# Base rows as (D + deviation) * xn, with the mean carried through the scan

## Chip, cores and metric

One NeuronCore of a Trainium2 chip runs the whole program. The metric is the device time of one execution in microseconds (us). Five engines work side by side: TensorE (PE; its weight loads are listed as PEld), VectorE (DVE), ScalarE (ACT), GpSimd (POOL) and SyncE (SP), which only issues transfers. They meet at semaphores.

## What is computed

The input `u` has 16 sequences of 512 tokens with 256 values each. The program layer-normalises it and adds a state-space layer and a routed mixture of eight experts. Cut to what matters here:

```python
x  = u                                     # (16, 512, 256)
xn = (x - mean) / sqrt(var + 1e-5)         # over the last axis
# state-space layer: 64 states, one decay per state
Bu = einsum('bld,nd->bln', xn, B_w)
h[t] = sigmoid(log_lambda) * h[t-1] + Bu[t]      # written as an FFT convolution
y  = einsum('bln,dn->bld', h, C_w) + D * xn
# mixture: 8 affinities per token, expert and capacity mask, two matrices with gelu
out = x + y + ffn(xn)
```

The part `x + y`, without the mixture, is called the base rows below.

## The kernel before

**Two stages.** The first goes over the 16 sequences ("batches", `b`), 512 tokens at a time. A batch sits as 128 partitions by four pieces of 256 values (`q` = 0 to 3), in two buffers in the region `area`: `xu_(b)` holds `x`, `xn_(b)` the normalised rows. The second stage, which the change doesn't touch, gathers tokens by expert and runs the two expert matrices, 39 tiles of 256 tokens. Between them is a short stretch that ranks affinities and builds index lists.

**The order is written by hand**: each engine has its own program in the source, and the engines meet only at the semaphores named in it. Per batch, in the first stage:

- DVE, in this order: `add_y(b-2)` (L1030) adds the state output from PSUM to the base rows; at even `b`, `rstd_of` (L1014 to L1018) turns the root of the variance of two later batches into the reciprocal deviation by a Newton step, five small instructions on 128x8 values, the last of which raises `rstd_ok`; `moments(b+4)` (L997) and, at odd `b`, `variance` (L1004, L1006); the scan `states(b)` (L1024), which runs the recurrence over the 512 tokens straight out of PSUM; `weight_scales` (L1034 to L1038), which takes a bound from PE and makes a scale for one block of expert weights; and `low_part` (L1053), which writes the low half of a weight block.
- ACT: `deviation` (L554, the root), `turned(b+1)` (L568), `normal(b+2)` (L560), which writes `xn` and raises `xn_ok`, then `high_part` (L582) and `weight_sum` (L573) of expert weights.
- PE: `turn(b+1)` (L726, eight 128x128 transposes of `xn`), `states_in(b)` (L744, the product with `B_w` and the router weights), `routed(b-1)` (L750), `states_out(b-1)` (L758, the product with `C_w`, after `add_y(b-2)` has emptied its PSUM tile) and `bound` (L772).
- POOL: two passes over the four pieces: L405 writes `dxn = xn * D`, L409 adds it to `xu` in place. `dx_ok` counts the passes; `add_y(b)` waits for the second one of its batch.

After the last batch PE runs two `zero_row`s (L801) and then `routed(15)`, for which DVE waits at L1163 to form the affinities.

Tiles of the rows below: `work` holds `dxn`, `xn` turned round, the states and small statistics; `ps_bu` the scan's input; `ps_y` the state output; `ps_t` turned rows; `bwt` the turned `B_w` and router weights; `ct` the turned `C_w`; `lam` the decays; `ring` weights as loaded.

Of the kernel before, what the change touches and what calls it, by code (L numbers as in the profile page):

```python
# [11 lines left out]
P = 128  # L12


def moe_ssm_kernel(nc, u, log_lambda, B_w, C_w, D_w, waff, W1, b1, W2, b2, threshold, out, xn_dram, base_dram, num_dram):
# [13 lines left out]
    UW = K * F  # L29
    NE = N + E  # L30
    QD = Q * D
# [21 lines left out]
    with ExitStack() as ctx:  # L53
        def sb(name, cols, dt=F32, rows=P):
            return ctx.enter_context(nc.sbuf_tensor(name, [rows, cols], dt))
# [37 lines left out]

        h_act = sb("h_act", 4 * E)
        inv_out = sb("inv_out", E)
# [4 lines left out]
        end9 = sb("end9", E + 1)  # L100
        tile_expert = sb("tile_expert", NT, I32)
        idx_x = sb("idx_x", 8, I32)
# [65 lines left out]
        stats = aff[:, 0:T * 6]  # L168
        mv, ve, nmr, newt = a_rows[:, 0:2 * T], a_rows[:, 2 * T:3 * T], a_rows[:, 3 * T:4 * T], a_rows[:, 4 * T:5 * T]
        junk = g_bc[:, 0:UW // 2].bitcast(F16)  # L170
        b1_all = g_bc[:, UW // 2:UW // 2 + E * P]
# [13 lines left out]
        st_b = ring[0:N, o:o + D]  # L185
        st_c = ring[:, o + D:o + D + K * N].rearrange("p (k n) -> p k n", k=K)
        st_w = ring[0:E, o + 2 * D:o + 3 * D]
# [18 lines left out]
        def psum(name, cols):  # L206
# [19 lines left out]
            "w_in0", "w_in1", "w_in2", "w_in3", "w_late0", "w_late1",  # L226
            "ve_ok", "std", "rstd_ok", "xn_ok", "xt_ok", "xt_out", "bu_ok", "scan_ok", "num_ok", "y_ok", "dx_ok", "base_ok",
            "xn_out0", "xn_out1", "xn_out2", "xn_out3", "xn_out4", "xn_out5", "xn_out6", "xn_out7",
# [138 lines left out]
        def _(pool):  # L367
# [3 lines left out]
            def link(ins):  # L371
# [5 lines left out]
                                 pattern=[[-1, P]], channel_multiplier=1))  # L377
            link(g.memset(lam[:, 3:4], 0.0))
            g.memset(ones[:], 1.0).then_inc(s["consts"], 1)
            pool.wait_ge(s["consts"], 1)  # L380
# [18 lines left out]
            for b in range(B):  # L399

                pool.wait_ge(s["xn_ok"], b + 1)
                wait(pool, s["dx_ok"], 2 * b)
                pieces = [slice(q * D, (q + 1) * D) for q in range(Q)]
                for x in pieces:
                    last = g.tensor_tensor(dxn[:, x], xn_(b)[:, x], d_bc[:], ALU.mult)  # L405
                last.then_inc(s["dx_ok"], 1)
                pool.wait_ge(s["dx_ok"], 2 * b + 1)
                for x in pieces:
                    last = g.tensor_tensor(xu_(b)[:, x], xu_(b)[:, x], dxn[:, x], ALU.add)  # L409
                last.then_inc(s["dx_ok"], 1)  # L410
# [128 lines left out]
        def _(act):  # L539
# [3 lines left out]
            act.dma_start(st_w, waff).then_inc(s["p_early"], 16)  # L543
            act.dma_start(st_c, C_w.rearrange("(k p) n -> p k n", p=P)).then_inc(s["p_early"], 16)
            act.dma_start(lam[0:N, 0:1], log_lambda).then_inc(s["p_early"], 16)
            act.dma_start(d_bc[:, :], D_w.partition_broadcast(P)).then_inc(s["p_late"], 16)
# [47 lines left out]
            act.wait_ge(s["p_early"], 4 * 16)  # L594
            a.activation(lam[0:N, 1:2], lam[0:N, 0:1], ACT.Exp, scale=-1.0).then_inc(s["lam_exp"], 1)
            for b in range(B):
# [22 lines left out]
            a.activation(signs, aff, ACT.Copy, accum_out=small[:, 16:17]).then_inc(s["affsum_ok"], 1)  # L619
            act.wait_ge(s["rows_t"], 1)  # L620
            a.copy(a_rows, ps_t[:, 0:S]).then_inc(s["rows_ok"], 1)
            act.wait_ge(s["aff_t"], 1)
            a.activation(small[:, 20:21], ps_num[:, AFF_AT:AFF_AT + 1], ACT.Exp, scale=-1.0 / (TOKENS * E), bias=thr_bc[:, :]).then_inc(s["exp_ok"], 1)
            a.activation(small[:, 62:63], lam_c, ACT.Gelu)
            act.wait_ge(s["dx_ok"], 2 * B)
            weight_sum(EARLY, junk_late)
# [89 lines left out]
        def _(pe):  # L716
# [17 lines left out]
            for k in range(K):  # L734
                t.transpose(ps_bu1[0:N, 128 + k * P:128 + (k + 1) * P], st_c[:, k, :], ident[:])
            for k in range(K):
# [3 lines left out]
            def states_in(b):  # L740
                pe.wait_ge(s["xt_out"], K * (b + 1))
                wait(pe, s["scan_ok"], b - 1)
                for k in range(K):
                    last = t.matmul(ps_bu[b % 2][0:NE, :], bwk[:, k, :], xnt[b % 2][:, k, :], start=(k == 0), stop=(k == K - 1))  # L744
                last.then_inc(s["bu_ok"], 1)

            def routed(b):
                pe.wait_ge(s["scan_ok"], b + 1)
                for q in range(Q):
                    last = t.transpose(ps_num[:, q * P + b * E:q * P + (b + 1) * E], every_q(hs[b % 2][N:NE, :], q),  # L750
                                       ident[N:NE, N:NE])
                last.then_inc(s["num_ok"], 1)

            def states_out(b):
                pe.wait_ge(s["scan_ok"], b + 1)
                wait(pe, s["base_ok"], b)
                for q in range(Q):
                    last = t.matmul(ps_y[:, q * D:(q + 1) * D], every_q(hs[b % 2][0:N, :], q), ct[0:N, :],  # L758
                                    start=True, stop=True)
                last.then_inc(s["y_ok"], 1)  # L760
# [215 lines left out]
        def _(dve):  # L976
# [32 lines left out]
            def rstd_of(i):  # L1009
                c0, c1 = 2 * i * Q, (2 * i + 2) * Q  # L1010
                r_, v_, n_ = rstd[:, c0:c1], ve[:, c0:c1], newt[:, c0:c1]
                dve.wait_ge(s["ve_ok"], i + 1)
                dve.wait_ge(s["std"], i + 1)
                link(v.reciprocal(r_, r_))  # L1014
                link(v.scalar_tensor_tensor(out=n_, in0=r_, scalar=-0.5, in1=r_, op0=ALU.mult, op1=ALU.mult))
                link(v.tensor_tensor(n_, n_, v_, ALU.mult))
                link(v.scalar_tensor_tensor(out=r_, in0=n_, scalar=1.5, in1=r_, op0=ALU.add, op1=ALU.mult))
                v.scalar_tensor_tensor(out=nmr[:, c0:c1], in0=mv[:, 2 * c0:2 * c1].rearrange("p (t m) -> p t m", m=2)[:, :, 0],  # L1018
                                       scalar=-1.0, in1=r_, op0=ALU.mult, op1=ALU.mult).then_inc(s["rstd_ok"], 1)

            def states(b):
# [59 lines left out]
            dve.wait_ge(s["pe_const"], 1)  # L1081
            v.tensor_copy(bwk[:, :, 0:N], ps_bu1[:, 0:K * N].rearrange("p (k n) -> p k n", k=K))
            v.tensor_copy(ct[0:N, :], ps_bu1[0:N, 128:128 + D])
            link(v.tensor_copy(bwk[:, :, N:NE], ps_bu1[:, 384:384 + K * E].rearrange("p (k n) -> p k n", k=K)))
            v.tensor_tensor(watsq.rearrange("p (k n) -> p k n", k=K), bwk[:, :, N:NE], bwk[:, :, N:NE], ALU.mult).then_inc(s["dve_const"], 1)
            dve.wait_ge(s["lam_exp"], 1)
            dve.wait_ge(s["consts"], 1)
            link(v.tensor_scalar(lam[0:N, 2:3], lam[0:N, 1:2], 1.0, None, ALU.add))
            link(v.reciprocal(lam[0:N, 3:4], lam[0:N, 2:3]))

# [420 lines left out]
```

## Time and profile before

| | |
|---|---|
| three runs | 634.14, 632.66, 630.95 us (median 632.66) |
| profiled execution, first to last instruction | 632.1 us |
| busy in it: PE / DVE / ACT / POOL | 580.8 / 431.0 / 432.6 / 460.8 us |
| 16 us to 149.9 us: PE / DVE / ACT / POOL | 114.75 / 116.97 / 95.64 / 110.88 us |

The second line is one execution with the hardware profiler on; no other time of that execution is at hand than its span, and the runs' median is 0.56 us above it. Busy time is the union of an engine's instructions. The last row is the loop over the 16 batches, from the first product to the affinities: no engine is busy throughout, so its length is set by waits of the engines on one another.

### The profile page before, as it was taken

To read this page: it belongs to the slowest core of one execution; us is meant where nothing else is said; L and a number is where in the kernel's file an instruction comes from. 1 tells how busy PE (TensorE), PEld (TensorE's weight loads), DVE (VectorE), ACT (ScalarE), POOL (GpSimd) and SP (SyncE) were. 2 spreads that over 40 slices of the span, in tenths; PEclk is the share of its full clock that TensorE was granted. 3 is DMA by queue.
4 is the path that set the end of the run, shared out by engine and by line. 5 is a ranking of instruction groups with operands and counts; after the bars stand their busy time and mean duration, and the time that the engine had idled before them with its cause. 6 is when DMAs were issued, how large, how long until landed. Compare 5 with 4: busy or idle time off the path is not lost.

```text
span 632.1 us, 16452 instructions
## 1 busy us (share of the span) xinstructions
PE 580.8 (92%) x4597; PEld 492.8 (78%) x4598; DVE 431.0 (68%) x831; ACT 432.6 (68%) x783; POOL 460.8 (73%) x618
## 2 busy tenths in 40 slices
PE   2987868989889999999999999999999999999992
PEld 1555545657678998989898898989898898989882
DVE  5789998987988989885655555645555555646554
ACT  4877677845978977886766767575766667575750
POOL 1999887971055434888878788888888888888855
PEclk9979778879799999999999999999999999999997
DMA  8993865736321314512222212122212212111110
GB/s 310 412 391 138 267 221 182 239 157 228 111 91 40 101 35 121 182 53 69 70 80 77 77 54 58 52 72 73 68 45 59 75 45 66 57 58 34 52 45 31
DMA packets 33588, 72.63 MB, mean 115 GB/s; under 512 B 6520, under 2 KB 19089, under 8 KB 33553
## 3 DMA queue, kind: packets, MB, share of 16 engines
q1 hardware_dynamic: 21488, 46.67, 20.9%
q0 software_dynamic: 11232, 25.20, 13.1%
q10 hardware_dynamic: 832, 0.31, 0.2%
q8 instruction: 19, 0.31, 0.2%
q14 instruction: 17, 0.13, 0.1%
HBM read 50.64 MB, written 27.00 MB: 123 GB/s over the span
## 4 chain that ended last, share of the span: by engine, by line
PE 75%; DVE 10%; issue 6%; ACT 5%; DMA 2%; POOL 1%; DVEq 0%; ACTq 0%; SPq 0%; POOLq 0%
PE ps_bu L919 10%; PE ps_bu L920 10%; PE ps_bu L921 10%; PE ps_t L890 5%; PE ps_t L892 5%; PE ps_t L891 5%; PE ps_y L892 5%; PE ps_y L890 5%; PE ps_y L891 5%; PE ps_bu L744 3%; ACT area L560 2%; PE ps_t L726 2%; PE ps_y L758 2%; PE ps_num L872 1%; PE ps_t L801 1%
## 5 line engine op out<-in xcount | busy, mean ns | idle before, releaser
L1364 DVE SCALAR_TENSOR_TENSOR ring<-ring,h_scale 128x512 f16<-128x512 f32 x156 | 115.9, 751 | 138.3 <-ACT ring L686 137.5
L919 PE MATMUL ps_bu<-area,ring 128*128 x616 | 167.9, 273 | 0.3 <-issue 0.3
L920 PE MATMUL ps_bu<-area,ring 128*128 x616 | 167.9, 273 | 0.0
L921 PE MATMUL ps_bu<-area,ring 128*128 x616 | 167.9, 273 | 0.0
L686 ACT ACTIVATE ring<-ring,h_act 128x512 f16<-128x512 f32 x144 | 104.0, 722 | 27.1 <-ACT ring L678 27.1
L494 POOL DMA_INDIRECT out<-ring,idx_b x74 | 94.7, 1280 | 17.3 <-issue 12.4
L456 POOL DMA_INDIRECT work<-xn_rows,idx_x x70 | 86.9, 1241 | 24.8 <-issue 24.2
L678 ACT ACTIVATE ring<-ps_t,b1t,inv_in 128x256 f32<-128x256 f32 x156 | 78.6, 556 | 33.2 <-PE ps_t L892 27.9
L504 POOL DMA_INDIRECT work<-base_rows,idx_b x74 | 79.2, 1070 | 17.1 <-issue 15.7
L890 PE MATMUL ps_t<-work,area 128*128 128x256 f16 x312 | 85.1, 273 | 1.7 <-ACT work L588 1.7
L892 PE MATMUL ps_t<-work,area 128*128 128x256 f16 x312 | 85.0, 273 | 0.0
L892 PE MATMUL ps_y<-work,area 128*128 128x256 f16 x312 | 85.0, 273 | 0.0
L891 PE MATMUL ps_t<-work,area 128*128 128x256 f16 x312 | 85.0, 273 | 0.0
L890 PE MATMUL ps_y<-work,area 128*128 128x256 f16 x312 | 85.0, 273 | 0.0
L891 PE MATMUL ps_y<-work,area 128*128 128x256 f16 x312 | 85.0, 273 | 0.0
L396 POOL TENSOR_TENSOR small<-ones 128x1 f32<-128x1 f32 x153 | 51.5, 336 | 42.1 <-DVE ring L1395 12.8
L678 ACT ACTIVATE ring<-ps_y,b1t,inv_in 128x256 f32<-128x256 f32 x156 | 78.1, 552 | 0.0
L405 POOL TENSOR_TENSOR work<-area,d_bc 128x256 f32<-128x256 f32 x64 | 61.3, 989 | 22.0 <-DMA thr_bc<-L_ffn_affinity_threshold 11.8
L919 PEld LDWEIGHTS ps_bu<-area,ring 128*128 128x128 f16 x616 | 60.3, 98 | 7.5 <-issue 0.6
L920 PEld LDWEIGHTS ps_bu<-area,ring 128*128 128x128 f16 x616 | 60.3, 98 | 7.0
L921 PEld LDWEIGHTS ps_bu<-area,ring 128*128 128x128 f16 x616 | 60.3, 98 | 6.9
L409 POOL TENSOR_TENSOR area<-area,work 128x256 f32<-128x256 f32 x64 | 49.6, 802 | 1.3
(289 smaller groups left out, 1074.3 us busy)
## 6 DMA issues: line engine op xcount, KB each, us to landing
ring<-L_ffn_W SPq DMA_DIRECT2D x14, 1024.0 KB, 6.4
xn_rows<-area SPq DMA_DIRECT2D x8, 1024.0 KB, 8.6
base_rows<-area SPq DMA_DIRECT2D x8, 1024.0 KB, 7.2
area<-L_attn_u SPq DMA_DIRECT2D x7, 1024.0 KB, 19.1
work<-L_ffn_W SPq DMA_DIRECT2D x3, 1024.0 KB, 5.8
area<-L_ffn_W SPq DMA_DIRECT2D x3, 1024.0 KB, 5.4
work<-base_rows,idx_b POOLq DMA_INDIRECT x74, 2.8
out<-ring,idx_b POOLq DMA_INDIRECT x74
```

The costliest lines, as they stand in the source:

```text
L456: g.indirect_dma_start(out=xg[r % 2][:, h * D:(h + 1) * D], out_offset=None, in_=xn_dram, in_offset=bass.IndirectOffsetOnAxis(ap=idx_all[: ...
L494: g.indirect_dma_start(out=out_rows, out_offset=bass.IndirectOffsetOnAxis(ap=(idx_x if ending(t_out) else idx_b)[:, 2 * ro + h:2 * ro + h ...
L504: g.indirect_dma_start(out=bg[rb % 2][:, h * D:(h + 1) * D], out_offset=None, in_=base_dram, in_offset=bass.IndirectOffsetOnAxis(ap=idx_b[ ...
L678: ins = a.activation(h32[:, c * W:(c + 1) * W], ps_h[qt][:, c % CQ * W:(c % CQ + 1) * W], ACT.Gelu, bias=b1t[:, bass.ds(e * C + c, 1)], sc ...
L686: a.activation(hhi[p][:, cs], h32[:, cs], ACT.Copy, scale=h_act[:, bass.ds(e * 4 + qt, 1)]).then_inc(s["f_hhi"], 1)
L890: t.matmul(dst, wh, xhi[p][:, k, :], start=(k == 0), stop=False)
L891: t.matmul(dst, wh, xlo[p][:, k, :], start=False, stop=False)
L892: last = t.matmul(dst, wl, xhi[p][:, k, :], start=False, stop=(k == K - 1))
L919: t.matmul(dst, hh, wh, start=(c == 0), stop=False)
L920: t.matmul(dst, hh, wl, start=False, stop=False)
L921: last = t.matmul(dst, hl, wh, start=False, stop=(c == C - 1))
L1364: v.scalar_tensor_tensor(out=hlo[p][:, cs], in0=h32[:, cs], scalar=h_scale[:, bass.ds(e, 1)], in1=hhi[p][:, cs], op0=ALU.mult, op1=ALU.sub ...
```

## The change

`x` equals `xn * sqrt(var + eps) + mean`, so `x + D * xn` is `(D + deviation) * xn + mean`. The change computes the base rows that way:

- DVE's `rstd_of` gets a sixth small instruction, `dev = rstd * (var + eps)`, after the one that raises `rstd_ok`.
- POOL's first pass writes `D + dev` for a piece: one tensor and one value per partition go in. It waits for `dev`, no longer for `xn`. The second pass multiplies it by `xn` into `xu`.
- The mean takes a row of its own. PE transposes the 128 means of each piece into row 0 of `ps_bu` (four transposes per batch behind `states_in`). The scan runs over 104 rows in place of 72, with a decay of 0 in row 0; the states are rows 1 to 64, the router rows begin at 96. `ct` has a row of ones, so that `states_out` (65 rows deep) adds the mean.
- Three small memsets come onto POOL at the start and one onto DVE; ACT waits for POOL's last pass before it copies the router rows (their tile now holds `dev`), where it used to wait three instructions later. Two small tiles move into `bwt`'s room.

```diff
-    NE = N + E
+    NB = N + 1
+    AT = 96
+    NE = AT + E
...
+            link(g.memset(lam[0:1, 0:1], 0.0))
+            link(g.memset(bwt[:, :], 0.0))
+            link(g.memset(st_c[:, :, 0:1], 1.0))
...
-                pool.wait_ge(s["xn_ok"], b + 1)
+                pool.wait_ge(s["dev_ok"], b // 2 + 1)
                 wait(pool, s["dx_ok"], 2 * b)
...
-                for x in pieces:
-                    last = g.tensor_tensor(dxn[:, x], xn_(b)[:, x], d_bc[:], ALU.mult)
+                for q, x in enumerate(pieces):
+                    last = g.tensor_scalar(dxn[:, x], d_bc[:], dev[:, b * Q + q:b * Q + q + 1], 1.0, ALU.add, ALU.mult)
                 last.then_inc(s["dx_ok"], 1)
+                pool.wait_ge(s["xn_ok"], b + 1)
                 pool.wait_ge(s["dx_ok"], 2 * b + 1)
                 for x in pieces:
-                    last = g.tensor_tensor(xu_(b)[:, x], xu_(b)[:, x], dxn[:, x], ALU.add)
+                    last = g.tensor_tensor(xu_(b)[:, x], xn_(b)[:, x], dxn[:, x], ALU.mult)
...
+            act.wait_ge(s["dx_ok"], 2 * B)
             a.copy(a_rows, ps_t[:, 0:S]).then_inc(s["rows_ok"], 1)
...
-            act.wait_ge(s["dx_ok"], 2 * B)
...
                 for k in range(K):
-                    last = t.matmul(ps_bu[b % 2][0:NE, :], bwk[:, k, :], xnt[b % 2][:, k, :], start=(k == 0), stop=(k == K - 1))
+                    t.matmul(ps_bu[b % 2][0:NE, :], bwk[:, k, :], xnt[b % 2][:, k, :], start=(k == 0), stop=(k == K - 1))
+                for q in range(Q):
+                    last = t.transpose(every_q(ps_bu[b % 2][0:1, :], q), mv[:, 2 * (b * Q + q):2 * (b * Q + q) + 1], ident[:])
                 last.then_inc(s["bu_ok"], 1)
...
-                    last = t.matmul(ps_y[:, q * D:(q + 1) * D], every_q(hs[b % 2][0:N, :], q), ct[0:N, :],
+                    last = t.matmul(ps_y[:, q * D:(q + 1) * D], every_q(hs[b % 2][0:NB, :], q), ct[0:NB, :],
...
+                v.tensor_tensor(dev[:, c0:c1], r_, v_, ALU.mult).then_inc(s["dev_ok"], 1)
...
+            link(v.memset(lam[0:1, 3:4], 0.0))
```

On POOL, the first batch of its loop and the start of the next read, before the change, (in brackets the semaphores that an instruction waits for):

```order
L405 TENSOR_TENSOR work<-area,d_bc 128x256 [waits xn_ok,p_late]
L405 TENSOR_TENSOR work<-area,d_bc 128x256 x3
L409 TENSOR_TENSOR area<-area,work 128x256 [waits dx_ok]
L409 TENSOR_TENSOR area<-area,work 128x256 x3
L405 TENSOR_TENSOR work<-area,d_bc 128x256 [waits dx_ok,xn_ok]
```

The same place in the changed program:

```order
L411 TENSOR_SCALAR work<-d_bc,work 128x256 [waits dev_ok,p_late]
L411 TENSOR_SCALAR work<-d_bc,work 128x256 x3
L416 TENSOR_TENSOR area<-area,work 128x256 [waits dx_ok,xn_ok]
L416 TENSOR_TENSOR area<-area,work 128x256 x3
L411 TENSOR_SCALAR work<-d_bc,work 128x256 [waits dx_ok,dev_ok]
```

The wait for `xn` has moved from the first pass to the second, and the first has become a pass with one tensor.

On PE, one batch in the middle of the loop, before:

```order
L726 MATMUL ps_t<-ident,area 128x128 x8
L744 MATMUL ps_bu<-work,bwt 72x512 x2
L750 MATMUL ps_num<-ident,work 128x8 x4
L758 MATMUL ps_y<-ct,work 128x256 x4
L772 MATMUL ps_g<-ident,wsum 128x128
```

And in the changed program:

```order
L734 MATMUL ps_t<-ident,area 128x128 x8
L752 MATMUL ps_bu<-work,bwt 104x512 x2
L754 MATMUL ps_bu<-ident,work 1x128 x4
L760 MATMUL ps_num<-ident,work 128x8 x4
L768 MATMUL ps_y<-ct,work 128x256 x4
L782 MATMUL ps_g<-ident,wsum 128x128
```

Four transposes stand ahead of `routed`, `states_out` and `bound`.

On DVE, at `rstd_of` with the instructions around it (an even batch early in the loop), before:

```order
L1030 TENSOR_TENSOR area<-ps_y,area 128x1024
L1014 RECIPROCAL rstd<-rstd 128x8
L1015 SCALAR_TENSOR_TENSOR work<-rstd 128x8
L1016 TENSOR_TENSOR work<-work 128x8
L1017 SCALAR_TENSOR_TENSOR rstd<-work,rstd 128x8
L1018 SCALAR_TENSOR_TENSOR work<-work,rstd 128x8
L997 BN_STATS work<-area 128x6 x4
```

And in the changed program:

```order
L1041 TENSOR_TENSOR area<-ps_y,area 128x1024
L1024 RECIPROCAL rstd<-rstd 128x8
L1025 SCALAR_TENSOR_TENSOR work<-rstd 128x8
L1026 TENSOR_TENSOR work<-work 128x8
L1027 SCALAR_TENSOR_TENSOR rstd<-work,rstd 128x8
L1028 SCALAR_TENSOR_TENSOR work<-work,rstd 128x8
L1030 TENSOR_TENSOR work<-rstd,work 128x8
L1007 BN_STATS work<-area 128x6 x4
```

The new instruction (L1030 of the changed file) stands ahead of the next batch's moments and scan.

## Rows read from the trace of the kernel before

**Rows 1.** Two stretches: length; busy us of PE, PEld, DVE, ACT, POOL; granted clock; DMA.

```profile
16.00:149.90 133.90, 114.75 (x423) 76.52 (x423) 116.97 (x262) 95.64 (x138) 110.88 (x128) 0.85 0.68 241
183.40:632.10 448.70, 433.69 (x3993) 389.58 (x3991) 274.44 (x462) 302.52 (x563) 341.21 (x460) 0.99 0.22 66
```

**Rows 2.** The chain that ended last, 16 to 150 us: start, duration, what.

```profile
18.02 3.41 PE ps_bu L744 x4
...
37.70 3.41 PE ps_bu L744 x4
...
66.28 1.58 ACT area L560 x3
...
67.90 1.97 PE ps_t L726 x8
69.87 3.12 PE ps_bu L744 x4
...
73.56 2.17 PE ps_y L758 x8
...
76.19 0.30 DVE wmax L1034
...
121.41 2.96 PE ps_bu L744 x4
...
135.43 3.62 PE ps_bu L744 x4
```

**Rows 3.** Waits, 16 to 150 us: total us, times, longest us.

```profile
PE ps_y L758 <- DVE area L1030: 10.2, 6, 2.1
...
POOL work L405 <- ACT area L560: 8.9, 6, 3.7
```

**Rows 4.** DVE's `rstd_of`, groups by line, 45 to 120 us: busy us, mean ns.

```profile
L1018 DVE SCALAR_TENSOR_TENSOR work<-work,rstd 128x8 f32<-128x8 f32 x5 | 2.7, 538 | 0.2
L1017 DVE SCALAR_TENSOR_TENSOR rstd<-work,rstd 128x8 f32<-128x8 f32 x5 | 2.2, 443 | 0.2
L1016 DVE TENSOR_TENSOR work<-work 128x8 f32<-128x8 f32 x5 | 2.2, 438 | 0.2
L1015 DVE SCALAR_TENSOR_TENSOR work<-rstd 128x8 f32<-128x8 f32 x5 | 1.3, 258 | 0.2
```

**Rows 5.** The same line over the whole span: duration ns, minimum/median/maximum.

```profile
L1016 DVE TENSOR_TENSOR work<-work x8: 166/606/649, 9.0 to 116.2; 128x8 f32<-128x8 f32 x8
```

**Rows 6.** POOL, in order of time, 62 to 84 us.

```profile
63.63 2.77 POOL L409 TENSOR_TENSOR area<-area,work 128x256 f32<-128x256 f32 x4
...
73.14 2.77 POOL L409 TENSOR_TENSOR area<-area,work 128x256 f32<-128x256 f32 x4
...
80.97 2.77 POOL L409 TENSOR_TENSOR area<-area,work 128x256 f32<-128x256 f32 x4
```

**Rows 7.** POOL groups, 0 to 183 us: busy us, mean ns, idle before.

```profile
L405 POOL TENSOR_TENSOR work<-area,d_bc 128x256 f32<-128x256 f32 x64 | 61.3, 989 | 22.0 <-DMA thr_bc<-L_ffn_affinity_threshold 11.8 <-ACT area L560 8.9
...
L433 POOL TENSOR_SCALAR work<-work,small 128x512 f32<-128x512 f32 x1 | 0.7, 686 | 0.0
```

**Rows 8.** ACT, in order of time, 55 to 75 us.

```profile
55.43 2.08 ACT L560 ACTIVATE area<-area,work,rstd 128x256 f32<-128x256 f32 x4
...
72.48 2.08 ACT L560 ACTIVATE area<-area,work,rstd 128x256 f32<-128x256 f32 x4
```

**Rows 9.** TensorE in three short stretches: busy us, granted clock, DMA.

```profile
41.10:43.80 2.70, 2.70 (x14) 0.86 1.01 394
...
73.00:75.70 2.70, 2.70 (x13) 1.00 0.94 291
...
139.00:140.30 1.30, 1.30 (x8) 0.50 0.00 0
```

**Rows 10.** PE, in order of time, 43 to 51 us.

```profile
43.79 0.49 PE L772 MATMUL ps_g<-ident,wsum 128*128 128x128 f32 x2
44.12 1.04 PE L726 MATMUL ps_t<-ident,area 128*128 128x128 f32 x8
```

More of the change, by code:

```diff
@@ L92, in moe_ssm_kernel @@
         h_scale = sb("h_scale", E)
-        h_act = sb("h_act", 4 * E)
+        h_act = part(bwt, NT + 1, 4 * E)
         inv_out = sb("inv_out", E)
@@ L100, in moe_ssm_kernel @@
         end9 = sb("end9", E + 1)
-        tile_expert = sb("tile_expert", NT, I32)
+        tile_expert = part(bwt, 0, NT).bitcast(I32)
         idx_x = sb("idx_x", 8, I32)
@@ L169, in moe_ssm_kernel @@
         mv, ve, nmr, newt = a_rows[:, 0:2 * T], a_rows[:, 2 * T:3 * T], a_rows[:, 3 * T:4 * T], a_rows[:, 4 * T:5 * T]
+        dev = a_rows[:, 5 * T:6 * T]
         junk = g_bc[:, 0:UW // 2].bitcast(F16)
@@ L185, in moe_ssm_kernel @@
         st_b = ring[0:N, o:o + D]
-        st_c = ring[:, o + D:o + D + K * N].rearrange("p (k n) -> p k n", k=K)
+        st_c = ring[:, o + D:o + D + K * NB].rearrange("p (k n) -> p k n", k=K)
         st_w = ring[0:E, o + 2 * D:o + 3 * D]
@@ L226, in moe_ssm_kernel @@
             "w_in0", "w_in1", "w_in2", "w_in3", "w_late0", "w_late1",
-            "ve_ok", "std", "rstd_ok", "xn_ok", "xt_ok", "xt_out", "bu_ok", "scan_ok", "num_ok", "y_ok", "dx_ok", "base_ok",
+            "ve_ok", "std", "rstd_ok", "dev_ok", "xn_ok", "xt_ok", "xt_out", "bu_ok", "scan_ok", "num_ok", "y_ok", "dx_ok", "base_ok",
             "xn_out0", "xn_out1", "xn_out2", "xn_out3", "xn_out4", "xn_out5", "xn_out6", "xn_out7",
@@ L543, in _ @@
             act.dma_start(st_w, waff).then_inc(s["p_early"], 16)
-            act.dma_start(st_c, C_w.rearrange("(k p) n -> p k n", p=P)).then_inc(s["p_early"], 16)
-            act.dma_start(lam[0:N, 0:1], log_lambda).then_inc(s["p_early"], 16)
+            act.dma_start(st_c[:, :, 1:NB], C_w.rearrange("(k p) n -> p k n", p=P)).then_inc(s["p_early"], 16)
+            act.dma_start(lam[1:NB, 0:1], log_lambda).then_inc(s["p_early"], 16)
             act.dma_start(d_bc[:, :], D_w.partition_broadcast(P)).then_inc(s["p_late"], 16)
@@ L594, in _ @@
             act.wait_ge(s["p_early"], 4 * 16)
-            a.activation(lam[0:N, 1:2], lam[0:N, 0:1], ACT.Exp, scale=-1.0).then_inc(s["lam_exp"], 1)
+            act.wait_ge(s["consts"], 1)
+            a.activation(lam[0:NB, 1:2], lam[0:NB, 0:1], ACT.Exp, scale=-1.0).then_inc(s["lam_exp"], 1)
             for b in range(B):
@@ L734, in _ @@
             for k in range(K):
-                t.transpose(ps_bu1[0:N, 128 + k * P:128 + (k + 1) * P], st_c[:, k, :], ident[:])
+                t.transpose(ps_bu1[0:NB, 128 + k * P:128 + (k + 1) * P], st_c[:, k, :], ident[:])
             for k in range(K):
@@ L749, in routed @@
                 for q in range(Q):
-                    last = t.transpose(ps_num[:, q * P + b * E:q * P + (b + 1) * E], every_q(hs[b % 2][N:NE, :], q),
-                                       ident[N:NE, N:NE])
+                    last = t.transpose(ps_num[:, q * P + b * E:q * P + (b + 1) * E], every_q(hs[b % 2][AT:NE, :], q),
+                                       ident[AT:NE, AT:NE])
                 last.then_inc(s["num_ok"], 1)
@@ L1081, in _ @@
             dve.wait_ge(s["pe_const"], 1)
[L1082 to L1085, printed above, removed]
+            dve.wait_ge(s["consts"], 1)
+            v.tensor_copy(bwk[:, :, 1:NB], ps_bu1[:, 0:K * N].rearrange("p (k n) -> p k n", k=K))
+            v.tensor_copy(ct[0:NB, :], ps_bu1[0:NB, 128:128 + D])
+            link(v.tensor_copy(bwk[:, :, AT:NE], ps_bu1[:, 384:384 + K * E].rearrange("p (k n) -> p k n", k=K)))
+            v.tensor_tensor(watsq.rearrange("p (k n) -> p k n", k=K), bwk[:, :, AT:NE], bwk[:, :, AT:NE], ALU.mult).then_inc(s["dve_const"], 1)
             dve.wait_ge(s["lam_exp"], 1)
-            dve.wait_ge(s["consts"], 1)
-            link(v.tensor_scalar(lam[0:N, 2:3], lam[0:N, 1:2], 1.0, None, ALU.add))
-            link(v.reciprocal(lam[0:N, 3:4], lam[0:N, 2:3]))
+            link(v.tensor_scalar(lam[0:NB, 2:3], lam[0:NB, 1:2], 1.0, None, ALU.add))
+            link(v.reciprocal(lam[0:NB, 3:4], lam[0:NB, 2:3]))
+            link(v.memset(lam[0:1, 3:4], 0.0))
             def setup():
```

## The prediction

> **What bounds the kernel now.** I read the page first, then the busy time by stretches, the chain that ended last, the waits, and last the instructions of DVE and POOL around the waits. The page gives PE 92% of the span. That is the second stage: from 183.4 us on PE is busy 433.69 of 448.70 us at a granted clock of 0.99 [rows 1], and the change puts nothing there. What it touches is the loop from 16 to 149.9 us, where PE, DVE, ACT and POOL are busy 114.75, 116.97, 95.64 and 110.88 of 133.90 us [rows 1]: four engines that are all nearly full, and none quite. So the question is what the waits hang on.
>
> POOL, which the change is about, is not waited for: of its own idle time 8.9 us stand before the first pass, until ACT has written `xn` [rows 3], and no row has an engine waiting for POOL's sums. It runs ahead of `add_y`. A shorter POOL loop is by itself worth nothing.
>
> The chain runs round the others once per two batches. Read from 66.28 us: ACT's `normal`, PE's `turn` at 67.90, `states_in` at 69.87, `states_out` at 73.56, DVE's `weight_scales` at 76.19 [rows 2]. From there it goes over the weight work and `add_y` to the next `rstd_of`, and back to `normal`. `rstd_of` is thus a link of it. `states_in` is on the chain five times, at 18.02, 37.70, 69.87, 121.41 and 135.43 us [rows 2].
>
> POOL does touch the chain in one way. An instruction of `rstd_of` on 128x8 values takes 166 ns at its fastest and 606 ns in the median [rows 5]. The slow ones stand beside a POOL pass: the calls at 63 and 81 us fall into second passes at 63.63 and 80.97 us [rows 6], whose pieces take 2.77 / 4 = 0.69 us each. DVE waits for a piece to end, then gets its turn.
>
> The Trainium skill ("SBUF — State Buffer", section "Who interferes with whom") says that a DVE instruction with two SBUF inputs contends with a GpSimd instruction that reads SBUF, which holds the port for its whole length. The trace agrees, 166 ns against 606. By that rule the new first pass, which still reads one tensor, is no free neighbour either: the relief must come from POOL being elsewhere in time.
>
> **The change part by part.**
>
> *POOL.* The nearest row for a pass with one tensor is L433: 686 ns for 512 values [rows 7]. For 256 it lies between half of that, 0.34 us, and all of it. I take 0.42, near the half, as only a fixed part doesn't shrink. A batch is then 4 x 0.42 + 2.77 = 4.45 us in place of 2 x 2.77 = 5.54. What counts more is that the first pass runs ahead of `xn`, so that POOL is done 2.77 us after `xn` is written, where both passes used to follow.
>
> *What this does to `rstd_of`.* The five calls between 45 and 120 us spend 5 x (538 + 443 + 438 + 258) ns = 8.39 us in their four two-input instructions [rows 4]; twenty undisturbed ones take 20 x 0.166 = 3.32 [rows 5]. The excess is 5.07 us, all on the chain. Does it go? ACT finishes `xn` of the odd batches ahead of the calls at 63 and 81 us at 55.43 + 2.08 = 57.51 and 72.48 + 2.08 = 74.56 us [rows 8]. POOL's second pass then ends 2.77 us later; DVE's own instructions interrupt a batch by 4 x (0.989 - 0.69) = 1.2 us on average [rows 6, 7]. That is 61.5 and 78.5 us, 2 and 3 us before the calls. I count the whole 5.07 as gone. Two earlier calls I leave as they are: POOL starts at about 16 us in both programs, after 11.8 us of waiting for its constants [rows 7], and works off a backlog there. If they went as well, the gain were 5.07 x 7 / 5 = 7.1. If the second pass still meets the calls, it is 0.
>
> *The four transposes per batch.* Priced by `turn`'s: eight in 1.04 us at full clock [rows 10], eight in 1.97 at half [rows 2], so four cost 0.52 or 0.98 us. They stand ahead of `routed`, `states_out` and `bound`, and lengthen the chain where `states_in` is on it. The granted clock just behind it is 0.86 at 41.1 us, 1.00 at 73.0 and 0.50 at 139.0 [rows 9]. I take 0.75 at 18.02 and 37.70, 0.52 at 69.87 and 121.41 (a `states_in` of 2.96 there, much like the 3.12), and 0.98 at 135.43: 3.5 us. Bounds are 5 x 0.52 = 2.6 and 5 x 0.98 = 4.9. In six more batches PE waits 10.2 us in all for `add_y` behind it [rows 3], 1.7 each, which covers them. In the last five, DVE's own moments and scan cover them; without that cover they cost up to 4.9 more.
>
> *The sixth instruction of `rstd_of`.* It comes after `rstd_ok`, so ACT, PE and the chain through them don't wait for it. Queued behind it are moments and scan. 0.17 us [rows 5], say 0.2 with the gap, at some three places where DVE itself carries the chain on: 0.6; bounds 0 and 7 x 0.2 = 1.4.
>
> *Costed at nothing.* The memsets, under POOL's 11.8 us of waiting [rows 7]; if they outlasted it, POOL's start would slip. The wider scan and product: both run over 512 columns, whatever the rows; the nearest row, `states_in` with 72 columns of weights, loads them beside the products. ACT's earlier wait for POOL's last pass: POOL has long finished when ACT gets there, and finishes earlier now. The later wait for `xn`: POOL has slack, 8.9 us [rows 3].
>
> *Sum.* -5.07 + 3.5 + 0.6 = -1.0 us. Against the span of 632.1 that is 631.1; the three runs' median is 632.66, 0.56 above the span, so I forecast 631.7. What a measurement here can tell from no change is about 0.5%, 3.2 us: under 629.5 is faster, over 635.8 slower. The forecast is no change. Its own range, with the gain between 3 and 7 us and the costs between 2.6 and 6, is 628.5 to 635.5.
>
> **The rivals.**
>
> *Faster: the lock was most of it.* The early calls gain too (7.1 us), the transposes run at full clock (2.6), the sixth instruction hides: -4.5, 628.2 us. For it: every slow `rstd_of` stands beside POOL, and a shorter backlog early on helps. Against it: the early passes run back to back until POOL has caught up. Chance 0.29.
>
> *Slower: PE becomes the bound.* What DVE gains, PE gives back, because the cover of the five batches whose transposes lie under DVE's work shrinks as that work shrinks. Ten batches at half clock cost 9.8 us, less 5.07, plus 0.6: +5.3, 638.0 us. It decides from 0.77 us each in ten batches (7.7 = 5.07 - 0.6 + 3.2). For it: PE's granted clock is 0.85 in the loop, and PE is as full as DVE [rows 1]. Against it: the stretches behind `states_in` at 73.0 us run at 1.00 [rows 9]. Chance 0.25.
>
> The Trainium skill ("TensorE: Matmul & The Clock Gate", "Part 4: PE-mode transpose") says that transposes don't bring the faster clock about. No row here shows that; by it the five places would cost 4.9, and the sum would be +0.4.
>
> *The relief isn't there.* The pass with one tensor takes as long as that with two, 0.69 us a piece. POOL's batch stays at 5.54 us, but its end is still set by the second pass behind `xn`, so `rstd_of` gains all the same except in the early part. This ends near the forecast, and is part of its chance.
>
> **How the numbers follow.** No change 0.46, faster 0.29, slower 0.25. The range reaches to a little beyond the faster case and nearly to the slower one: 627 to 637.5.
>
> **What would show it.** In the changed profile: POOL's first pass at about 0.42 us a piece, and idle time in front of the second, until ACT; the four instructions of `rstd_of` near 0.17 us from 45 us on; the five `states_in` places longer by 0.5 to 1 us; PE's wait for `add_y` well under 10.2 us; the stretch to DVE's affinities (L1163) ending within 3 us of 149.9. I am wrong if `rstd_of` stays stretched, if the pass with one tensor costs much more than 0.69, or if PE's clock in the loop moves clearly from 0.85 either way.

## The result: 1.25% faster, where no change was forecast

The changed kernel takes 625.77 us (median of four runs, 623.82 to 626.37), the kernel before 633.4 beside it (630.95 to 634.74). The ratio is 0.9875, 95% interval 0.9851 to 0.9899: 7.9 us less, 6.4 to 9.4. The forecast was 631.7, its range 627 to 637.5; the time lies under both.

**Where it comes from.** In the profiled executions the affinities stand at 149.86 us before (L1163) and at 142.44 after (L1175); from there to the end it is 482.2 us before and 482.2 after. All of it is gained in the loop. Two stretches of the changed kernel, with the columns of [rows 1]:

```profile
16.00:142.40 126.40, 111.24 (x487) 80.05 (x487) 111.40 (x269) 95.77 (x137) 87.79 (x128) 0.92 0.70 257
...
176.00:624.60 448.60, 433.69 (x3992) 389.51 (x3991) 274.64 (x462) 302.41 (x563) 341.69 (x460) 0.99 0.22 66
```

POOL's work falls from 110.88 to 87.79 us, and TensorE's granted clock rises from 0.85 to 0.92. The second stage is the same to a few hundredths.

POOL's passes in the changed kernel (groups by line; busy us, mean ns, idle before), to be held against [rows 7]:

```profile
L416 POOL TENSOR_TENSOR area<-area,work 128x256 f32<-128x256 f32 x64 | 55.1, 894 | 3.5 <-ACT area L567 1.8
L411 POOL TENSOR_SCALAR work<-d_bc,work 128x256 f32<-128x256 f32 x64 | 32.7, 531 | 28.2 <-DVE work L1030 13.4 <-DMA thr_bc<-L_ffn_affinity_threshold 12.7 <-POOL area L416 2.1
```

With DVE's interruptions in it, a piece of the first pass takes 531 ns on average in place of 989, and POOL now sits idle 13.4 us in front of it for DVE's `dev`: it runs ahead of the loop.

What `rstd_of` has beside it, in order of time (start, us; in brackets the idle time before, and what ended it). First three of POOL's passes:

```profile
17.66 1.85 POOL L411 TENSOR_SCALAR work<-d_bc,work 128x256 f32<-128x256 f32 x4 [12.69 <-DMA thr_bc<-L_ffn_affinity_threshold]
...
44.81 2.78 POOL L416 TENSOR_TENSOR area<-area,work 128x256 f32<-128x256 f32 x4
...
64.45 4.92 POOL L411 TENSOR_SCALAR work<-d_bc,work 128x256 f32<-128x256 f32 x4 [4.84 <-DVE work L1030]
```

Then instructions of the three calls on DVE that go with them:

```profile
18.18 0.43 DVE L1026 TENSOR_TENSOR work<-work 128x8 f32<-128x8 f32 x1
...
44.82 0.74 DVE L1026 TENSOR_TENSOR work<-work 128x8 f32<-128x8 f32 x1
45.60 0.65 DVE L1027 SCALAR_TENSOR_TENSOR rstd<-work,rstd 128x8 f32<-128x8 f32 x1
...
63.70 0.17 DVE L1026 TENSOR_TENSOR work<-work 128x8 f32<-128x8 f32 x1
63.90 0.17 DVE L1027 SCALAR_TENSOR_TENSOR rstd<-work,rstd 128x8 f32<-128x8 f32 x1
```

The call at 63 us is undisturbed: POOL had ended its pass and waits for this call. So are those that follow, but for one instruction of 0.60 us at 78.8. The three earlier calls are not, since POOL still works off its backlog there. Beside a piece of the shorter first pass a DVE instruction of these calls takes up to 0.43 us in place of 0.17, beside one of the second 0.60 to 0.76.

The four two-input instructions of all seven calls in the loop, in the kernel before, 16 to 149 us (groups by line; busy us, mean ns):

```profile
L1016 DVE TENSOR_TENSOR work<-work 128x8 f32<-128x8 f32 x7 | 3.5, 498 | 0.2
L1018 DVE SCALAR_TENSOR_TENSOR work<-work,rstd 128x8 f32<-128x8 f32 x7 | 3.4, 491 | 0.2
L1017 DVE SCALAR_TENSOR_TENSOR rstd<-work,rstd 128x8 f32<-128x8 f32 x7 | 3.0, 433 | 0.2
...
L1015 DVE SCALAR_TENSOR_TENSOR work<-rstd 128x8 f32<-128x8 f32 x7 | 1.8, 256 | 0.2
```

and in the changed kernel, 16 to 142 us:

```profile
L1025 DVE SCALAR_TENSOR_TENSOR work<-rstd 128x8 f32<-128x8 f32 x7 | 2.3, 328 | 0.2
L1028 DVE SCALAR_TENSOR_TENSOR work<-work,rstd 128x8 f32<-128x8 f32 x7 | 2.2, 308 | 0.2
L1027 DVE SCALAR_TENSOR_TENSOR rstd<-work,rstd 128x8 f32<-128x8 f32 x7 | 2.1, 306 | 0.2
L1026 DVE TENSOR_TENSOR work<-work 128x8 f32<-128x8 f32 x7 | 2.0, 287 | 0.2
```

Undisturbed they would be 28 x 0.166 = 4.65 us. So the stretch, which is what they take beyond that, is 7 x (498 + 491 + 433 + 256) ns - 4.65 = 7.1 us before and 8.6 - 4.65 = 4.0 after.

The transposes, and the end of the loop on the chain that ended last, of the changed kernel (start, us, what):

```profile
111.89 0.44 PE ps_bu L754 x4
...
133.49 0.44 PE ps_bu L754 x4
133.93 0.57 PE ps_num L760 x4
134.50 0.42 PE ps_g L782 x2
134.91 6.91 PE ps_t L811 x32
```

and of the kernel before:

```profile
140.35 8.90 PE ps_t L801 x32
```

Four transposes are 0.44 us on the chain. Behind them the 32 products of the zero rows take 6.91 us in place of 8.90, because the first of them ran at half clock before. These 2 us aren't POOL's alone: `e16_old_passes` below has 6.91 us here too, and hardly a gain.

PE's wait for `add_y` and ACT's for `rstd_of`, 16 to 142.4 us (total us, times, longest us), as in [rows 3]:

```profile
ACT area L567 <- DVE work L1028: 9.5, 7, 3.1
...
PE ps_y L768 <- DVE area L1041: 8.9, 6, 1.7
```

ACT's wait in the kernel before, 16 to 150 us:

```profile
ACT area L560 <- DVE work L1018: 15.0, 7, 5.3
```

It has gone from 15.0 to 9.5 us. PE's wait has hardly moved from 10.2.

### The profile page after: what moved, and what is told of

Its sections match the earlier page's. It is cut to its first block, busy times and chain, and to the rows that moved or that the text cites. A ratio compares the mean times of both kernels' runs of the same rounds, so it can differ in the third digit from the quotient of the medians.

```text
span 624.6 us, 16610 instructions
## 1 busy us (share of the span) xinstructions
PE 577.1 (92%) x4661; PEld 496.5 (79%) x4662; DVE 425.9 (68%) x840; ACT 432.8 (69%) x783; POOL 438.7 (70%) x621
## 4 chain that ended last, share of the span: by engine, by line
PE 72%; ACT 7%; DVE 7%; issue 5%; DMA 3%; SPq 3%; POOL 2%; ACTq 0%; DVEq 0%; POOLq 0%
PE ps_bu L929 10%; PE ps_bu L931 10%; PE ps_bu L930 10%; PE ps_t L900 5%; PE ps_t L902 5%; PE ps_t L901 5%; PE ps_y L900 5%; PE ps_y L902 5%; PE ps_y L901 5%; DMA xn_rows<-area 3%; ACT work L646 3%; SPq L286 2%; PE ps_y L768 2%; PE ps_bu L752 1%; PE ps_g L882 1%
## 5 line engine op out<-in xcount | busy, mean ns | idle before, releaser
L694 ACT ACTIVATE ring<-ring,bwt 128x512 f16<-128x512 f32 x144 | 103.9, 722 | 27.5 <-ACT ring L686 27.5
L402 POOL TENSOR_TENSOR small<-ones 128x1 f32<-128x1 f32 x153 | 52.8, 345 | 41.5 <-DVE ring L1407 12.5
L416 POOL TENSOR_TENSOR area<-area,work 128x256 f32<-128x256 f32 x64 | 55.1, 894 | 3.5 <-ACT area L567 1.8
L411 POOL TENSOR_SCALAR work<-d_bc,work 128x256 f32<-128x256 f32 x64 | 32.7, 531 | 28.2 <-DVE work L1030 13.4
```

The source lines that it names most:

```text
L694: a.activation(hhi[p][:, cs], h32[:, cs], ACT.Copy, scale=h_act[:, bass.ds(e * 4 + qt, 1)]).then_inc(s["f_hhi"], 1)
```

## The experiments

Two theories stood after the result. **Relief:** DVE's calls lose their stretch by POOL, that is worth more than was counted, and the transposes cost less. **Clock:** the added transposes raise TensorE's clock in the loop, and that is the gain. All ratios are to the kernel before on the same chip, in five rounds; a hundredth of the ratio is 6.3 us.

### The two parts apart

`e1_transposes_alone`: the kernel before, with four transposes per batch whose result the product overwrites.

```diff
             def states_in(b):
...
+                for q in range(Q):
+                    t.transpose(every_q(ps_bu[b % 2][0:1, :], q), mv[:, 2 * (b * Q + q):2 * (b * Q + q) + 1], ident[:])
                 for k in range(K):
```

> The kernel before, with only the four mean transposes per batch added on PE (their row is overwritten by the product that follows, so the output doesn't change). Filler theory (the transposes keep TensorE busy, its granted clock in the loop rises from 0.85 towards 0.92 as in the changed kernel, and that pays for them): 0 to 4 us faster than before, clock 0.89 or more from 16 to 150 us. Relief theory (the gain comes from POOL being out of DVE's way, the transposes only cost): 2 to 5 us slower than before, clock 0.83 to 0.87.

Measured 1.0001 (0.9982 to 1.0019): 0.0 us, -1.1 to +1.2. `states_in` in the kernel before, 16 to 138 us (group by line; busy us, mean ns):

```profile
L744 PE MATMUL ps_bu<-work,bwt 128*72 128x512 f32 x64 | 39.7, 754 | 0.0
```

The same and the transposes ahead of it, in this kernel:

```profile
L746 PE MATMUL ps_bu<-work,bwt 128*72 128x512 f32 x64 | 33.9, 658 | 0.0
...
L744 PE MATMUL ps_bu<-ident,work 128*1 128x128 f32 x64 | 11.4, 310 | 0.0
```

The whole stretch, columns as in [rows 1], in the kernel before:

```profile
16.00:138.00 122.00, 102.93 (x381) 67.47 (x381) 108.54 (x250) 92.15 (x135) 110.40 (x128) 0.86 0.72 259
```

and in this kernel:

```profile
16.00:138.00 122.00, 107.24 (x458) 73.16 (x459) 110.08 (x252) 91.97 (x135) 111.00 (x128) 0.92 0.72 261
```

The transposes take 11.4 us of PE, the clock goes from 0.86 to 0.92, and the products behind them get 5.8 us shorter. That cost and return cancel is the likely reading; the two were not measured apart. The clock of this execution is the highest of its kernel: over the whole span it is 0.973, where all twelve average 0.961 and those of the kernel before 0.955. The clock rises and no time is gained, so the clock theory falls as the cause of the gain, and the prediction's price falls too.

`e2_no_transposes`: the changed kernel without them (the mean is left out).

```diff
-                for q in range(Q):
-                    last = t.transpose(every_q(ps_bu[b % 2][0:1, :], q), mv[:, 2 * (b * Q + q):2 * (b * Q + q) + 1], ident[:])
```

> The changed kernel without the four mean transposes per batch (the mean is missing from the base rows). Filler theory: the clock in the loop falls back to about 0.85 and the gain shrinks to 3 to 5 us over the kernel before (ratio near 0.994). Relief theory: the clock stays near 0.92 and the gain grows by the transposes' 2 to 4 us, to 10 to 12 us (ratio near 0.983).

Measured 0.9875 (0.9853 to 0.9898), the changed kernel's own ratio, at a loop clock of 0.87. Neither theory had this: the clock falls, and the gain neither shrinks nor grows.

`e8_transposes_twice`: the changed kernel with each group of four issued twice.

```diff
+                for q in range(Q):
+                    t.transpose(every_q(ps_bu[b % 2][0:1, :], q), mv[:, 2 * (b * Q + q):2 * (b * Q + q) + 1], ident[:])
```

> The changed kernel with the four mean transposes made twice per batch (once more ahead of the product, overwritten by it). Filler theory as the first runs leave it (transposes cost what they return in clock): within 2 us of the changed kernel, clock from 16 us to the affinities at 0.92 or more. Cost theory (0.5 to 0.6 us on the chain at some five places, no return): 2.5 to 3 us slower than the changed kernel, clock as it was.

Measured 0.9879 (0.9863 to 0.9895). The loop clock of the profiled execution is 0.89, where the clock theory had 0.92 or more; over the whole span that execution has 0.965, the other three 0.976 to 0.979. None, four and eight transposes per batch give one time.

`e16_old_passes`: the changed kernel with POOL's two passes as they were.

```diff
-                pool.wait_ge(s["dev_ok"], b // 2 + 1)
+                pool.wait_ge(s["xn_ok"], b + 1)
...
-                    last = g.tensor_scalar(dxn[:, x], d_bc[:], dev[:, b * Q + q:b * Q + q + 1], 1.0, ALU.add, ALU.mult)
+                    last = g.tensor_tensor(dxn[:, x], xn_(b)[:, x], d_bc[:], ALU.mult)
...
-                    last = g.tensor_tensor(xu_(b)[:, x], xn_(b)[:, x], dxn[:, x], ALU.mult)
+                    last = g.tensor_tensor(xu_(b)[:, x], xu_(b)[:, x], dxn[:, x], ALU.add)
```

> The changed kernel with GpSimd's two passes as they were (first xn * D behind xn, then added to x); everything else of the change stays: the sixth instruction of rstd_of, the 104 rows of the scan, the four transposes, the moved wait of ACT. It adds the mean a second time to the base rows. If the whole gain comes from GpSimd's passes, 1.000, or 1 to 2 us slower through the sixth instruction, 1.000 to 1.003. If the rest of the change brings time of its own (the changed kernel is 7.9 us faster with some 4.4 us less stretch in DVE's small instructions), 2 to 4 us faster: 0.994 to 0.997.

Measured 0.9988 (0.9972 to 1.0005): everything but the passes is worth -0.8 us, -1.8 to +0.3. ACT's wait for `rstd_of` is 15.4 us, as in the kernel before. The gain comes from POOL's passes.

### What POOL costs, and in which calls

`e5_no_passes`: the kernel before without POOL's passes and the waits for them (D * xn is left out).

```diff
-            for b in range(B):
-                pool.wait_ge(s["xn_ok"], b + 1)
...
-                dve.wait_ge(s["dx_ok"], 2 * b + 2)
```

> The kernel before without POOL's two passes (D * xn is left out of the base rows), and nothing else changed: the upper bound of what relief from POOL can give. Relief theory: at least as fast as the changed kernel, 8 to 14 us faster than before, rstd_of at 0.17 us throughout, and the clock above 0.9 because the chain between PE's stretches is shorter. Filler theory: 5 to 7 us faster at most (the stretch of rstd_of, 7.1 us), the clock stays near 0.85.

Measured 0.9844 (0.9814 to 0.9875): 9.9 us, with the instructions of `rstd_of` at 0.17 us and the loop clock at 0.86, as in the kernel before. The relief theory had the clock above 0.9; the gain comes without it.

`e6_no_passes_transposes`: the same, with the transposes of `e1_transposes_alone`.

> As the kernel without POOL's passes, with the four mean transposes per batch added on PE (overwritten). Relief theory: 2 to 4 us slower than the kernel without them. Filler theory: up to 4 us faster than it, with a higher clock.

Measured 0.9813 (0.9792 to 0.9833). Here the transposes seem to bring 2 us, where the relief theory had them cost 2 to 4; the intervals overlap.

Four kernels shorten the passes of some batches of the kernel before to one value (D * xn is left out for these), by this edit with another condition each:

```diff
-                pieces = [slice(q * D, (q + 1) * D) for q in range(Q)]
+                n = D if b >= 4 else 1
+                pieces = [slice(q * D, q * D + n) for q in range(Q if b >= 4 else 1)]
...
-                    last = g.tensor_tensor(dxn[:, x], xn_(b)[:, x], d_bc[:], ALU.mult)
+                    last = g.tensor_tensor(dxn[:, x], xn_(b)[:, x], d_bc[:, 0:n], ALU.mult)
```

`e12_free_setup` shortens the last two batches, `e13_free_loop` all but these, `e14_free_early` the first four, `e15_free_later` batches 4 to 13.

> The kernel before with GpSimd's two passes of the last two batches over one value instead of four pieces of 256 (their D * xn is left out), so that nothing of GpSimd stands beside DVE's small setup instructions at 123 to 139 us, while the calls of rstd_of up to 102 us are as they were. If the stretch of the setup instructions is part of the gain, they lose 2.8 us (4.36 to 1.57 for six of them, as in the changed kernel) and the call at 116 us up to 1: 1.5 to 3.5 us, 0.994 to 0.998. If only the calls of rstd_of count, as the prediction had it, under 1 us: 0.999 to 1.000.

Measured 0.9996 (0.9978 to 1.0014). The setup instructions, small DVE instructions ahead of the affinities, run undisturbed in its trace, and no time is gained: their stretch costs nothing that shows.

> The complement: GpSimd's passes of batches 0 to 13 over one value, those of the last two as before (D * xn of 14 batches is left out). All seven calls of rstd_of near 0.17 us per instruction, the setup instructions behind the loop as in the kernel before. If only rstd_of counts, all of what leaving out every pass brought (9.9 us, 0.984). If the setup instructions have their share, 6.5 to 8 us: 0.987 to 0.990.

Measured 0.9856 (0.9834 to 0.9877): 9.1 us. What POOL costs, it costs in the loop.

> The kernel before with GpSimd's passes of the first four batches over one value instead of four pieces of 256 (their D * xn is left out): the calls of rstd_of at 18 and 32 us are undisturbed (3.1 us of stretch before, by the four instructions), those from 46 us on about as before. If the early calls count like the later ones, 2 to 3 us (0.995 to 0.997). If time lost there is hidden, as the changed kernel suggests, whose early calls are still stretched, under 1 us: 0.999 to 1.000.

Measured 0.9952 (0.9935 to 0.9969): 3.0 us. The 3.1 us of stretch in the expectation are too many: the two calls have 2.0, the 7.1 of all seven less the 5.07 of the later five. Where the rest of the 3.0 comes from wasn't followed further.

> The kernel before with GpSimd's passes of batches 4 to 13 over one value (their D * xn is left out), those of the first four and the last two as before: the calls of rstd_of from 46 us on are undisturbed, the two early ones are not. This is the relief that the prediction sized at 5.07 us. By that sizing, one to one with the stretch of the instructions, 0.992. If it is worth more than the stretch itself, as the changed kernel suggests, 7 to 9 us: 0.986 to 0.989.

Measured 0.9908 (0.9891 to 0.9924): 5.8 us, 4.8 to 6.9. The two parts add up to 8.8, near the 9.1 of the whole.

### Place or length of the first pass

`e3_two_tensors_ahead`: the changed kernel, its first pass with two tensors again, still ahead of `xn` (the base rows are scaled by D * D in place of D + deviation). `e4_one_tensor_behind`: with one tensor, but behind `xn`.

```diff
-                    last = g.tensor_scalar(dxn[:, x], d_bc[:], dev[:, b * Q + q:b * Q + q + 1], 1.0, ALU.add, ALU.mult)
+                    last = g.tensor_tensor(dxn[:, x], d_bc[:], d_bc[:], ALU.mult)
```

> The changed kernel with a first pass on POOL that again takes two tensors (D times D; the base rows are scaled wrongly), still ahead of xn. Place theory (the gain comes from POOL's first pass running ahead of xn, so that POOL is elsewhere when rstd_of runs): most of the gain stays, 5 to 8 us faster than before. Length theory (the gain comes from the first pass being 0.46 us a piece in place of 0.69, so that POOL is busy for 4.6 us a batch in place of 5.6): most of it goes, 1 to 3 us faster than before.

```diff
+                pool.wait_ge(s["xn_ok"], b + 1)
                 pool.wait_ge(s["dev_ok"], b // 2 + 1)
...
-                pool.wait_ge(s["xn_ok"], b + 1)
                 pool.wait_ge(s["dx_ok"], 2 * b + 1)
```

> The changed kernel with POOL's first pass waiting for xn again, as in the kernel before; it still takes one tensor. Place theory: most of the gain goes, 1 to 3 us faster than before, with slow instructions of rstd_of beside POOL again. Length theory: 5 to 8 us faster than before.

Measured 0.9906 (0.9883 to 0.9930) and 0.9898 (0.9872 to 0.9924): 6.0 and 6.5 us. Either half alone brings most of the 7.9; they overlap and don't add up.

### The early part, and passes kept out of the calls

`e7_early_d`: the changed kernel with a semaphore of its own for the load of D, which takes three other loads out of POOL's first wait. `e9_after_again` and `e10_early_d_again` repeat the changed kernel and this one side by side, and `e11_before_early_d` makes the edit in the kernel before.

```diff
-            pool.wait_ge(s["p_late"], 4 * 16)
+            pool.wait_ge(s["d_in"], 16)
...
-            act.dma_start(d_bc[:, :], D_w.partition_broadcast(P)).then_inc(s["p_late"], 16)
+            act.dma_start(d_bc[:, :], D_w.partition_broadcast(P)).then_inc(s["d_in"], 16)
```

> The changed kernel with a semaphore of its own for the load of D, so that POOL's first pass no longer waits for three further small loads. Relief theory: POOL starts some us before 17.7, its backlog is gone before the calls of rstd_of at 31 and 44 us, which then run undisturbed; 1 to 2 us faster than the changed kernel (ratio to the kernel before near 0.985). If the load of D is itself what lands late, nothing changes (0.9875).

> The changed kernel once more, as the yardstick of the next two kernels. Every theory: a ratio of 0.987 to 0.988 to the kernel before; the loop up to the affinities 7 to 8 us shorter.

> The changed kernel with a semaphore of its own for the load of D, so that POOL's first pass does not wait for three other loads and starts about 4 us earlier. If the rest of the loss lies in POOL passes that run late because of that start, it is about 1 us (0.15%) under the changed kernel, as one earlier comparison had it (0.9863 against 0.9875). If POOL only meets other calls of rstd_of instead, no difference: within 0.1%.

> The kernel before with a semaphore of its own for the load of D, nothing else changed: POOL starts some 3 us earlier and has less backlog, both passes still follow xn. If POOL's backlog makes it meet the calls of rstd_of and the small instructions behind the loop, 1 to 3 us under the kernel before (0.995 to 0.998). If the place of the passes behind xn and their length alone decide it, 1.000.

Measured 0.9863 (0.9848 to 0.9879) in the first comparison; in the second 0.9876 (0.9847 to 0.9905) for the changed kernel and 0.9854 (0.9832 to 0.9876) with the early D. Twice a little under, both times within the intervals. In the kernel before 1.0003 (0.9989 to 1.0018): an earlier start alone is worth nothing.

`e17_after_free_early`: the changed kernel, POOL's passes of the first four batches over one value (their base rows are left out; the edit of `e14_free_early`).

> The changed kernel with GpSimd's passes of the first four batches over one value in place of four pieces of 256 (their base rows are left out). In it the calls of rstd_of at 18 and 32 us are still stretched by 2 us. If freeing them is worth here what it was worth in the kernel before (3.0 us), 0.983. If the changed kernel already hides that, 0.987.

Measured 0.9834 (0.9819 to 0.9849): 2.6 us under the changed kernel. In its trace not only the two early calls are undisturbed but the third as well, at 43 us; together the three have 3.5 us of stretch in the changed kernel. So what is left stretched there still costs time.

`e18_passes_behind_rstd` takes that up without leaving anything out: two waits keep POOL's passes out of the calls.

```diff
-                pool.wait_ge(s["dev_ok"], b // 2 + 1)
+                pool.wait_ge(s["dev_ok"], max(b // 2 + 1, 2))
...
+                if b % 2 == 1:
+                    pool.wait_ge(s["dev_ok"], min((b + 1) // 2 + 2, PAIRS))
                 pool.wait_ge(s["xn_ok"], b + 1)
```

> The changed kernel with two waits added on GpSimd: the second pass of every odd batch (and the first pass of all) also waits until DVE has finished the call of rstd_of that comes next in its order, so that no pass stands beside a call; nothing is left out. If the stretch of the calls is what GpSimd costs the loop, all seven calls are at 0.17 us per instruction, and it comes near the kernels with clean calls: 0.982 to 0.985 against the kernel before, 1.5 to 3.5 us under the changed kernel. If the later passes make add_y, xn's store or a weight block wait instead, 0.988 or more.

Measured 623.11 us (622.99 to 624.25), 0.9846 (0.9833 to 0.9860). `rstd_of` in it (groups by line, 16 to 138 us):

```profile
L1029 DVE SCALAR_TENSOR_TENSOR rstd<-work,rstd 128x8 f32<-128x8 f32 x7 | 1.2, 166 | 0.2
L1028 DVE TENSOR_TENSOR work<-work 128x8 f32<-128x8 f32 x7 | 1.2, 166 | 0.2
L1027 DVE SCALAR_TENSOR_TENSOR work<-rstd 128x8 f32<-128x8 f32 x7 | 1.2, 166 | 0.2
L1030 DVE SCALAR_TENSOR_TENSOR work<-work,rstd 128x8 f32<-128x8 f32 x7 | 1.2, 166 | 0.2
```

POOL's waits for the calls in the same stretch (total us, times, longest us):

```profile
POOL area L418 <- DVE work L1032: 20.4, 6, 6.5
POOL work L411 <- DVE work L1032: 14.0, 1, 14.0
```

and the one wait of another engine for POOL, in which `add_y` needs its sums:

```profile
DVE area L1043 <- POOL area L418: 1.4, 1, 1.4
```

All 28 instructions are at 166 ns, for 34 us in which POOL waits and 1.4 us in which DVE waits for it. The ratio is that of the kernel without any pass (0.9844), although other small DVE instructions are still stretched: `variance` takes 360 ns a time here and 393 in the kernel before, where without passes it takes 172. So by these two ratios what POOL costs, it costs through the calls of `rstd_of`, to within some 2 us. By the ratios this kernel is 1.8 us under the changed one; the intervals overlap.

## Why the prediction was wrong, step by step

**What bounds the loop: right.** No engine waits for POOL in the loop, and yet POOL costs the loop 9.1 us (`e13_free_loop`), through DVE's `rstd_of`, a link of the chain (`e18_passes_behind_rstd`).

**POOL's passes: right, a little low.** 1.85 us for four pieces is 0.46 a piece, where 0.42 was taken; a batch is 4.62 us and not 4.45. That the place of the first pass counts more than its length did not hold: each brings 6 us without the other.

**The relief: the mechanism was right, the size too small.** The passes were put at 5.07 us. Between `e16_old_passes` and the changed kernel, which differ in them alone, they are worth 7.1 (5.3 to 9.0 by both intervals). In the kernel before, freeing the calls from 46 us on is worth 5.8. Not all of these were freed by the change: the call at 44.4 us, counted as undisturbed, keeps 1.5 us of stretch. The two earlier calls stayed as they were, as the prediction left them; not seen was that some 3 us lie in the early part.

**The four transposes, +3.5 us: this is the step that failed.** Measured 0.0 (-1.1 to +1.2). Two things were wrong in it. In the changed kernel the price on the chain is 0.44 to 0.48 us, under the lower of the two bounds, and it stands there at three places, 1.36 us together, where five were counted:

```profile
L754 PE MATMUL ps_bu<-ident,work x64: 272/273/364, 20.8 to 133.7; 128*1 128x128 f32 x64
```

Each is 273 ns from start to end, overlapped with its neighbours; but for the first of one group, at 364, all ran at full clock here. The higher price was not far off where it applies: in `e1_transposes_alone` four groups ran at half clock, 421 ns each, and one of them is on the chain at 0.85 us, where 0.98 was put:

```profile
69.26 0.85 PE ps_bu L744 x4
```

And the clock was taken as given by place, where it moved with the change: with the transposes the mean `states_in` instruction is 658 ns in place of 754. The prediction named "PE's clock in the loop moves clearly from 0.85" as a sign that it is wrong; the clock moved to 0.92.

The Trainium skill ("TensorE: Matmul & The Clock Gate", "Part 4: PE-mode transpose") says that transposes don't bring the faster clock about, and 4.9 us were worked out by it. In `e1_transposes_alone` nothing but transposes was added, the granted clock rose, from 0.86 to 0.92 in the stretch that was profiled and from 0.955 to 0.961 over the whole span in the mean of all executions, and the cost is at most 1.2 us. For transposes that stand among products, as here, the measurement decides against it. Whether it is the transposes themselves or the gaps that they fill isn't told apart.

**The sixth instruction and the edits at nothing:** together with the transposes -0.8 us (-1.8 to +0.3, `e16_old_passes`), where +4.1 were put. A small cost of the sixth instruction can't be told from none.

**The sum.** Forecast was -1.0 us, measured is -7.9, 6.9 further. (The prediction's own range comes out of its terms as 628.3 to 635.7, not 628.5 to 635.5; nothing hangs on that.) Of these, 4.9 are costs that did not come (+4.1 put, -0.8 measured) and 2.0 the relief (-5.07 put, -7.1 measured). With 0 for the transposes, the prediction's own sum is -5.07 + 0.6 = -4.5, or 628.2 us, the time that it gave to the faster rival. Why the relief is worth 7.1 us stays open. From its parts come -5.8 for the later calls, +1.5 for the one still stretched if its stretch counts one to one, and -0.8 for the rest, together -5.1; that is 2.8 short of -7.9, 0.7 to 4.9 by the three intervals. The clock by itself isn't the cause, since without the transposes the ratio is the same at 0.87. That the stretch by rows falls by only 3.1 us, where the loop gains 7.4, says the same: a call's delay can cost more than its length, and no run here showed by which instruction.

**The rivals.** "The lock was most of it" came nearest, at 628.2 us, but only in part by its reasons: the transposes did run at full clock, while the two early calls did not gain, with 2.0 us of stretch before and after. "PE becomes the bound" fell with the price of the transposes: PE's wait for `add_y` is still 8.9 us. "The relief isn't there" was priced near the forecast; `e3_two_tensors_ahead`, which is that case, gains 6.0.

## What to carry to other kernels

Ask of an engine that nobody waits for which instructions of its neighbours stand beside it, and try a wait that keeps its passes out of the very call that they disturb. Here that brought as much as leaving the passes out (0.9846 and 0.9844), 1.8 us more than the change alone, though the intervals overlap. Price an addition to PE as an addition alone, and don't book it at the clock of the trace before, as the addition itself may change that clock. If two edits free the same calls, their gains overlap and mustn't be added up.

## What was not expected of the hardware

- A 128x256 piece on POOL with one tensor and one value per partition takes 0.46 us, with two tensors 0.69. Beside the one a two-input DVE instruction of 0.17 us takes up to 0.43, beside the other 0.60 to 0.76. The Trainium skill ("SBUF — State Buffer", "Who interferes with whom") has such a DVE instruction contend with any GpSimd instruction that reads SBUF; the rows agree for both passes, and the shorter piece gives the shorter wait.
- 64 transposes with an output of one row, 11.4 us of PE in `e1_transposes_alone`, cost the kernel at most 1.2 us. The granted clock of the loop went from 0.86 to 0.92 there, and from 0.87 to 0.92 between the changed kernel without and with them. Over the whole span, in the mean of all executions, these steps are 0.955 to 0.961 and 0.958 to 0.968. With twice as many it is 0.974, and the time is the same.
